# Transposing two score chunks per PSUM bank in windowed attention, with one window's scores computed later

### What is the reference?

```python
def _sliding_window_attn(Q, K, V, scale, window):
    half = window // 2
    for i in range(0, S, half):
        end = min(i + window, S)
        scores = jnp.einsum('bhqd,bkd->bhqk', Q[:, :, i:end], K[:, i:end]) * scale
        attn = jax.nn.sigmoid(scores)
        attn = attn / jnp.sum(attn, axis=-1, keepdims=True)
        wout = jnp.einsum('bhqk,bkd->bhqd', attn, V[:, i:end])
        # neighbouring windows overlap by half and are blended linearly
        ...
...
x = x + _L0_attn_ref(xn, Wq, Wk, Wv, Wo) + _L0_ffn_ref(xn, gate_q, gate_s, up_q, up_s, down_q, down_s)
```

### What was edited?

Two chunks of a window are now transposed one after the other into the two halves of one PSUM bank, and one copy of 1,024 columns moves both to SBUF, where before each chunk had its own bank and its own copy of 512. A head has 8 such copies in place of 16, still alternating between ScalarE and VectorE. The transposes of a pair wait until both of its chunks are scaled. In the list of a head's operations the scores of window 3 move from between the transposes of windows 1 and 2 to behind the first product and the rope of the next head.

```diff
-                    for c in range(nqc):
+                    for c0 in range(0, nqc, 2):
                         bki = 4 + (pt_i % 2)
                         fs, fv = tbank_free[pt_i % 2]
 
-                        def c_tp(t, c=c, bki=bki, pw=p_sb[w % 2]):
+                        def c_tp(t, c0=c0, bki=bki, pw=p_sb[w % 2]):
                             ins = None
-                            for kc in range(4):
-                                ins = t.transpose(
-                                    bankbf(bki)[:, kc * 128:(kc + 1) * 128],
-                                    pw[:, c * 512 + kc * 128:
-                                       c * 512 + kc * 128 + 128],
-                                    sb_id[:, :])
+                            for dc in range(2):
+                                for kc in range(4):
+                                    ins = t.transpose(
+                                        bankbf(bki)[:, (dc * 4 + kc) * 128:
+                                                    (dc * 4 + kc + 1) * 128],
+                                        pw[:, (c0 + dc) * 512 + kc * 128:
+                                           (c0 + dc) * 512 + kc * 128 + 128],
+                                        sb_id[:, :])
                             return ins
-                        tw = [(s_ps, ps_of_chunk[(h, w, c)]), (fs, fv)]
-                        if c == 0:
+                        tw = [(s_ps, max(ps_of_chunk[(h, w, c0)],
+                                         ps_of_chunk[(h, w, c0 + 1)])),
+                              (fs, fv)]
+                        if c0 == 0:
                             tw.append((s_av, slot_free[slot]))
                         pl.op("tensor", c_tp, waits=tw, incs=[(s_pt, 1)])
-                        pchunk_free[(w % 2, c)] = s_pt.v
+                        pchunk_free[(w % 2, c0)] = s_pt.v
+                        pchunk_free[(w % 2, c0 + 1)] = s_pt.v
...
-                        def c_te(o, c=c, bki=bki, slot=slot, eng=eng):
+                        def c_te(o, c0=c0, bki=bki, slot=slot, eng=eng):
                             dap = pt_sb[slot][:, :].rearrange(
                                 "p (k q) -> p k q", q=512)[
-                                :, :, c * 128:c * 128 + 128]
-                            sap = bankbf(bki)[:, 0:512].rearrange(
-                                "p (k q) -> p k q", q=128)
+                                :, :, c0 * 128:c0 * 128 + 256]
+                            sap = bankbf(bki)[:, 0:1024].rearrange(
+                                "p (c k q) -> p k c q", c=2, q=128)
...
                     win_scores(h, 2)
                     win_transposes(h, 1)
-                    win_scores(h, 3)
                     win_transposes(h, 2)
                     av_block(h, 0)
                     if h + 1 < NH:
                         q_rot_rope(h + 1)
+                    win_scores(h, 3)
                     win_scores(h, 4)
                     win_transposes(h, 3)
                     win_transposes(h, 4)
```

### What does the profiler show before the change?

The page is one execution under the profiler, slowest core; times in us unless marked ns, Lnnn a source line. Parts: engine busy times, 40 slices in busy tenths (PEclk is TensorE's granted clock), DMA queues, the critical chain, the costliest instruction groups (busy, mean ns, idle before and its releaser), DMA issues. The chain is left out here.

```text
span 6592.2 us, 74255 instructions; the slowest of 8 cores (6545.5 to 6592.2 us)
## 1 busy us (share of the span) xinstructions
PE 5365.3 (81%) x26831; PEld 2658.4 (40%) x26831; DVE 2150.9 (33%) x4627; ACT 789.2 (12%) x2647; POOL 457.2 (7%) x781
## 2 busy tenths in 40 slices
PE   1566776667769979999999999999967867786768
PEld 1433333333338864444444444444433323232323
DVE  4244334443331113333333333333322222222223
ACT  4233333333320000000000000000000000000000
POOL 0000000000000000000000000000011111111111
PEclk7777777777779999999999999999988988898889
DMA  5211111111114446776666666677779999999998
GB/s 184 49 23 20 20 20 26 20 20 20 20 34 109 100 117 146 161 162 161 162 162 162 162 163 162 163 163 163 163 181 242 234 231 240 247 232 233 239 239 214
DMA packets 315613, 917.59 MB, mean 139 GB/s; under 512 B 20224, under 2 KB 124800, under 8 KB 262912
## 3 DMA queue, kind: packets, MB, share of 16 engines
q0 software_dynamic: 183056, 673.27, 45.7%
q1 hardware_dynamic: 132208, 239.59, 11.7%
HBM read 1194.31 MB, written 58.21 MB: 190 GB/s over the span
## 5 line engine op out<-in xcount | busy, mean ns | idle before, releaser
L990 PE MATMUL pb<-dqb,ytl 128*128 128x512 bf16 x5504 | 1294.7, 397 | 443.9 <-DVE fb_v L71 443.7
L852 PE MATMUL pb<-xnt,gq 128*128 128x512 bf16 x5504 | 1204.6, 380 | 27.0 <-DVE fb_v L71 27.0
L852 PE MATMUL pb<-xnt,uq 128*128 128x512 bf16 x5504 | 1202.0, 379 | 0.0
L990 PEld LDWEIGHTS pb<-dqb,ytl 128*128 128x128 bf16 x5504 | 552.8, 101 | 1185.8 <-issue 605.3
L829 DVE SCALAR_TENSOR_TENSOR gq<-gq,gb 128x4096 bf16<-128x4096 int16 x86 | 380.6, 4425 | 1502.2 <-DMA gb<-gss 1502.2
L852 PEld LDWEIGHTS pb<-xnt,gq 128*128 128x128 bf16 x5504 | 538.4, 98 | 679.2 <-issue 30.8
L852 PEld LDWEIGHTS pb<-xnt,uq 128*128 128x128 bf16 x5504 | 539.3, 98 | 648.6
L972 DVE SCALAR_TENSOR_TENSOR dqb<-dqb,db 128x2048 bf16<-128x2048 int16 (+1 forms) x176 | 394.5, 2244 | 1193.5 <-DMA db<-dss 1193.5
L617 PE MATMUL pb<-sb_id,p_sb 128*128 128x128 bf16 x2048 | 249.0, 280 | 324.4 <-DVE fb_v L71 247.6
L744 PE MATMUL pb<-wo,at_sb 128*128 128x256 bf16 x4096 | 456.2, 275 | 49.0 <-DVE fb_v L71 31.1
L504 PE MATMUL pb<-xnt,wq 128*128 128x512 bf16 x2048 | 476.4, 393 | 10.8 <-DMA wq<-wqt 10.8
(11 more groups left out here) (70 smaller groups left out, 2302.0 us busy)
## 6 DMA issues: line engine op xcount, KB each, us to landing
ytl<-ytb SPq DMA_DIRECT2D x168, 1024.0 KB, 14.0
gq<-gqt POOLq DMA_DIRECT2D x86, 1024.0 KB, 8.5
uq<-uqt POOLq DMA_DIRECT2D x86, 1024.0 KB, 14.5
gb<-gss POOLq DMA_DIRECT2D x86, 1024.0 KB, 17.3
ub<-uss POOLq DMA_DIRECT2D x86, 1024.0 KB, 20.1
dqb<-dqt POOLq DMA_DIRECT2D x168, 512.0 KB, 20.5
db<-dss POOLq DMA_DIRECT2D x168, 512.0 KB, 21.8
wq<-wqt POOLq DMA_DIRECT2D x32, 1024.0 KB, 8.1
```

The costliest lines, as they stand in the source:

```text
L852: ins = t.matmul(pbank[bki][:, :], src[:, j * 128:(j + 1) * 128].bitcast(BF16), xnt[:, j * TOWN + ts * 512: j * TOWN + ts * 512 + 512], st ...
L990: ins = t.matmul(pbank[tc][:, :], ytl[par][:, ici * TOWN + tc * 128: ici * TOWN + (tc + 1) * 128], dqb[par][:, ici * 512:(ici + 1) * 512] ...
```

### What were the times without the change?

| | |
|---|---|
| time, median of 3 | 6592.41 us (6583.84 to 6605.88) |
| the profiled execution, its own time | 6593.69 us |
| its span on the slowest core | 6592.2 us |
| spans of the eight cores | 6545.5 to 6592.2 us |
| mean granted TensorE clock | 0.883 to 0.888 |
| TensorE matmul busy | 5365.3 us (81%) |
| VectorE busy | 2150.9 us (33%) |
| ScalarE busy | 789.2 us (12%) |

### What was predicted before the run?

Only the heads change (1,650 of 6,592 us), where TensorE waits about 15 us a head for ScalarE and VectorE. Saving 3.6 us and losing 2.9 gives 0.7 a head, 22 in 32: 6,570 us, range 6,532 to 6,612.

### Faster or slower?

New time over old: 0.9904, so faster.

The kernel after takes 0.9904 of the time before, 95% interval 0.9880 to 0.9927. On 6,593 us (the median of before over all its runs) that is 63 us less, between 48 and 79, so about 6,530 us. The prediction was 22 us less, 6,570 us, with a range of 6,532 to 6,612.

What follows compares the result with a forecast made beforehand.

Steps and rivals of the forecast that it cites:

- forecast of 0.7 us a head: Attention heads: 3.6 us saved in the first half less 2.9 us lost in the second, 22 us in 32 heads.
- The first half of a head, from window 2's scores to the first product: Stretch of 12.75 us before; window 3's scores and two bank waits leave it, product at about 9.15 us, 3.6 us saved.
- The second half, from the rotation matmuls to the second product: Stretch of 13.34 us set by VectorE; four moved normalisations (3.3 us) behind the rope, product at 16.25 us, 2.9 us lost.
- The wide copies: PSUM copies of twice the width: estimated 0.7 us on VectorE (512 columns take 0.42), 1.0 on ScalarE (now 0.6).
- the strongest counter-case, copies of double price: Copies cost nearly double: first half saves 2.9 us, second loses 3.6, a head 0.7 us longer, 6,615 us; slower 0.20.
- TensorE is at its lower clock in both halves already, so the clock gives nothing.: Both halves of a head: TensorE already at the lower clock, so the clock's term in the forecast was nothing.
- My sum for that half: First half of a head: VectorE's evacuation starts at 4.9 us, ScalarE copies from 7.95, product starts at about 9.15 us.

### Why was the prediction right in direction and a third of the size?

The change made the kernel 63 us faster (interval 48 to 79), of 6,593. The main cause is the pairing: one copy of 1,024 columns in place of two of 512 takes away turns in which TensorE waited for a bank that VectorE or ScalarE had yet to empty. With the pairing alone, and window 3's scores where they had been, the kernel took 0.9797 of the time before, twice the gain of the whole change, and a head 47.8 us in place of 51.2. The move of window 3's scores alone gave 1.0027, nothing; together with the pairing it costs 1.7 us a head (49.5 against 47.8 us).

The pairing acts in two ways: TensorE has fewer turns to wait for, and it is longer at the higher of its two clock levels (2.4 GHz; the lower is 1.2), so that the same matmuls take less time. In the first half of a head (one head of each kernel) TensorE was busy for 7.14 us before and 5.05 with the pairing alone, for the same matmuls, and idle for 5.61 and 5.08. No run has the one without the other, so how the 3.4 us that the pairing saves a head divide between them is not shown. An estimate of the clock's part is 0.9 us: the sum made for that run ahead of it, without help of the clock, gave 48.7 us a head, and 47.8 were measured.

The forecast of 0.7 us a head was the small difference of two large terms, 3.6 us less and 2.9 us more, and both terms came out close; what it left out weighs more than itself. Point by point:

- **The first half of a head, from window 2's scores to the first product, was forecast to lose 3.6 us.** It lost 4.0 (12.86 to 8.82). The mechanism was the one forecast: in VectorE's queue the copy of window 1 starts 4.9 us after window 2's scores, before and after, and the rest follows from it.
- **The second half, from the rotation matmuls to the second product, was forecast to gain 2.9 us.** It gained 3.0 (13.04 to 16.02). Window 3's four normalisations stand behind the rope and ahead of window 4's two, and the copy that frees the bank stands behind all six. With the move alone the second half grew by 3.3 us, and with that copy given to ScalarE it shrank by 0.5.
- **The wide copies were estimated at 0.7 us on VectorE and 1.0 on ScalarE.** They take 0.689 and 1.017 (rows below, core 3). The Trainium skill, page "ScalarE: Activation LUTs", section "What ACT_TABLE_LOAD costs", gives 186 ns + 0.833 ns per element for an activation with immediate scale and bias, which is an estimate of 1.04 us for 1,024; the trace agrees, with 1.017. The Trainium skill, page "VectorE: DVE Perf Modes", section "Why PSUM operands drop a tier", says that a copy from PSUM gets at most the 2x mode, and none for fp32; here the step from 512 to 1,024 columns cost 0.689 - 0.422 = 0.267 us, or 0.52 ns a column, half of the 1.04 at which copies of f32 from PSUM widen (424 ns at 256 columns, 691 at 512), so the trace agrees. So the strongest counter-case, copies of double price, didn't come about.

```profile
L639 DVE COPY pt<-pb 128x512 bf16<-128x512 bf16 x187 | 78.9, 422 | 79.6 <-PE pb L617 79.5 <-issue 0.2
L644 DVE COPY pt<-pb 128x1024 bf16<-128x1024 bf16 x98 | 67.5, 689 | 59.5 <-PE pb L618 59.2
L645 ACT ACTIVATE pt<-pb 128x1024 bf16<-128x1024 bf16 x99 | 100.7, 1017 | 166.2 <-PE pb L618 166.2
```

- **"TensorE is at its lower clock in both halves already, so the clock gives nothing."** This is the step that failed: the clock's term of the sum was put at nothing, and it was about 0.9 us a head, more than the 0.7 us of the whole forecast. The reading did not hold for the kernel before either: the first 4.13 us of its first half had the full clock, and its second half had 0.63 (rows below). In the kernel after three things moved. From the second product to the first projection a head takes 3.96 us in place of 4.20, and from the first projection to the second 10.38 in place of 10.75, together 0.6 us for the same matmuls. And in the first half the sixteen transposes of window 2 run in 1.05 us in the heads where the higher level holds that long, and in about 1.5 in the others. My sum for that half, with the lower level, was 9.15 us; the heads in which they take 1.05 us need 8.5, the mean is 8.82. That is 0.3 us more. The sum of the waits alone was 0.7 us a head, and 0.7 + 0.6 + 0.3 = 1.6, against 1.66 measured. That the 0.3 us are the clock's is read from these rows and not tested by a run.

The granted clock of the stretches shows it (the third from last number; 0.5 is the lower level and 1.0 the higher). Core 3 before: the first half of a head in two parts and as a whole, then its second half.

```profile
1390.37:1394.50 4.13, 1.92 (x13) 0.76 (x11) 1.80 (x12) 3.87 (x16) 0.53 (x1) 1.00 0.60 85
1394.50:1403.12 8.62, 5.22 (x29) 2.71 (x30) 4.69 (x30) 4.94 (x20) 0.00 (x0) 0.50 0.40 84
1390.37:1403.12 12.75, 7.14 (x42) 3.46 (x41) 6.49 (x40) 8.80 (x34) 0.53 (x1) 0.66 0.47 84
1406.48:1419.83 13.35, 5.06 (x30) 2.72 (x29) 9.27 (x27) 3.47 (x12) 0.00 (x0) 0.63 0.00 1
```

Core 3 after: the first halves of two heads, one after the other, then what follows the second product in each, up to the first projection.

```profile
1411.95:1420.87 8.92, 3.85 (x38) 2.48 (x37) 3.76 (x20) 5.65 (x18) 0.53 (x1) 0.85 0.63 118
1462.15:1470.64 8.49, 3.45 (x37) 2.14 (x36) 3.76 (x20) 5.65 (x18) 0.53 (x1) 0.93 0.65 124
1440.41:1444.63 4.22, 4.22 (x15) 2.02 (x16) 0.55 (x1) 0.07 (x1) 0.00 (x0) 0.50 0.02 4
1489.99:1493.80 3.81, 3.81 (x15) 1.93 (x16) 0.17 (x1) 0.00 (x0) 0.00 (x0) 0.56 0.00 0
```

Before, the clock had fallen 4.13 us into this half, and the other 8.6 of its 12.7 us ran at the lower level. After, the transposes are packed closer behind the projection, the clock falls in window 2's or behind them, and the first product follows within 3 us. The Trainium skill, page "TensorE: Matmul & The Clock Gate", section "What's actually happening", says that the gate's ratio goes by how busy the engine has been of late. By that rule more work in the waits would raise the clock behind them. A run with twelve useless matmuls a head, placed in two of TensorE's waits for VectorE, agrees: on top of the whole change it shortened the head by another 1.6 us, to 47.84, and the second product took about 1.9 us in place of 3.57 in about half of the heads. The first half of a head, where nothing had been added, stayed at 8.82 us, so of that stretch the run says nothing.

What stays open: the heads explain some 52 us of the 63 (from the first projection to the output projection the four cores lost 50 to 57 us). The last stage, from its first matmul to its last, took 1,689 to 1,714 us on the cores before and 1,681 to 1,693 on the four cores after; but with the move alone, and heads as before, it took 1,662 to 1,705 us. No run tests it, and the interval of the ratio holds 52 us as well, so that a gain beside the heads is not shown. With the pairing alone it was 107 us in the heads and 134 in all by the ratio, whose interval of 95 to 173 holds 107 too. That the earlier end of the first half raises the clock after the second product, 16 us later, is argued and not shown: with the pairing alone that stretch stayed at 4.22 us in every head of core 1, and with the whole change it alternates between 4.22 and about 3.7 from head to head. Why the move, which took 3.4 us out of the first half when it was made alone, takes only 1.2 out of it beside the pairing was not followed in the traces either.

### What carries over to other kernels?

Where an engine works through its list in order, follow the queue of that engine and not the data: a copy that frees a bank is as late as the last item before it, and price merged copies by the turns that they take away, here 2.8 us in the first half of a head and 0.3 in the second. Moving work from one waiting stretch to another on the same engine gains only the difference of the two, and can undo half of a gain made beside it, so time the two parts of such a change apart. Where TensorE's granted clock lies between its levels, a sum of waits is not enough: take the durations of the same matmuls at either level from the rows and give the clock a term of its own.

### What did the runs show of the hardware?

- Idle time of TensorE has a price beyond itself. Its second product (12 matmuls) took 3.31 to 3.57 us in the heads of the kernel after (cores 1 and 3), and 1.90 us in about half of the heads where useless matmuls ran in the waits before it. A kernel with more TensorE work was the faster one, 47.84 against 49.46 us a head.
- The clock can repeat with the heads of a loop. With heads of 49.5 us, the stretch from the second product to the first projection alternated between 4.22 and about 3.7 us in successive heads over the whole stage; before, with heads of 51.1 us, and with the pairing alone, with heads of 47.8, it was 4.22 in nearly every head (3.84 on core 0, whose trace has the product without its first matmul, 11 in place of 12). That the length of the head decides this is a guess; the kernels differ in more.
- VectorE's copy from PSUM of 1,024 bf16 columns took 0.689 us, two of 512 take 0.844. ScalarE's took 1.017, two take 1.174.
